# Local attention with its band mask added on VectorE, and an expert stage cut 10 to 6

### What does this kernel compute?

```python
def local_attention(q, k, v):            # 8 heads of 64, WINDOW = 64
    ...
    sim = jnp.einsum('bhwid,bhwjd->bhwij', bq, bk)
    mask = (i < j) | (i > j + WINDOW) | (j == -1)
    sim = jnp.where(mask, -jnp.finfo(sim.dtype).max, sim)
    attn = jax.nn.softmax(sim, axis=-1)
    out = jnp.einsum('bhwij,bhwjd->bhwid', attn, bv)
...
topk_p, topk_i = jax.lax.top_k(probs, TOP_K)      # 2 of 8 experts
...
for e in range(N_EXPERTS):
    h = new_gelu(xf @ Wfc[e] + bfc[e]) @ Wproj[e] + bproj[e]
    routed = routed + h * gate[:, e:e + 1]
return shared + routed
```

### What does the change do?

The mask products leave TensorE. VectorE adds a float32 band to the scores on their way from PSUM to the probabilities' buffer, takes the maxima there, and ScalarE works in place. For the first head the band's columns are reordered (the 128 own keys, then the 64 before them), so the two heads' 64 earlier keys stand side by side and are transposed together: three transposes instead of four. The first head's earlier values then have to be on partitions 0 to 63, and a DMA per 128 tokens copies them there. The score buffers come free when the band is added, not after the exponentials.

The last expert stage is cut into 10 and 6 sequences instead of 8 and 8: 47 and 31 tiles, and the first part's mixing is spread over the second part's tiles.

```diff
@@ local_attention_phase: PE @@
-                exped.wait(pe, b, 2 * (u - 1))
+                masked.wait(pe, b, u - 1)
...
-                for e in range(2):
-                    nc.tensor.matmul(PA[:, u % 2, e, c0:2 * P], net.ident_b[:], band[:, c0 - WINDOW:], start=True, stop=False)
+                c0 = 0 if t else WINDOW
                 for e in range(2):
                     rows = slice(e * DH64, (e + 1) * DH64)
-                    nc.tensor.matmul(PA[:, u % 2, e, c0:2 * P], qT[rows, par, hp, t * P:(t + 1) * P], kT[rows, par, hp, k0:(t + 1) * P],
-                                     start=False, stop=True).then_inc(scored.sem, 1)
+                    runs = [(c0, (t + 1) * P - SPAN + c0, SPAN - c0)] if e or not t else [(0, t * P, P), (P, t * P - WINDOW, WINDOW)]
+                    for to, k0, n in runs:
+                        mm = nc.tensor.matmul(PA[:, u % 2, e, to:to + n], qT[rows, par, hp, t * P:(t + 1) * P], kT[rows, par, hp, k0:k0 + n],
+                                              start=(to == c0), stop=(to + n == SPAN))
+                    mm.then_inc(scored.sem, 1)
...
+                if t:
+                    nc.tensor.transpose(PT[:, 0], flat[:, P:2 * P], ident)
                 for e in range(2):
-                    for kt in range(0 if t else 1, 2):
-                        tr = nc.tensor.transpose(PT[:, 2 * e + kt], prob[:, u % 4, e, kt * P:(kt + 1) * P], ident)
+                    tr = nc.tensor.transpose(PT[:, 1 + e], flat[:, 2 * P * e:2 * P * e + P] if t else prob[:, u % 4, e, WINDOW:], ident)
...
-                for kt in range(0 if t else 1, 2):
-                    for e in range(2):
-                        h = 2 * hp + e
-                        mm = nc.tensor.matmul(PO[e * DH64:(e + 1) * DH64, hp], v[:, par, t - 1 + kt, h * DH64:(h + 1) * DH64],
-                                              pt[:, u % 2, e, kt], start=(kt == 0 or t == 0), stop=(kt == 1),
-                                              tile_position=(0, e * DH64))
+                for e in range(2):
+                    h = 2 * hp + e
+                    mm = nc.tensor.matmul(PO[e * DH64:(e + 1) * DH64, hp], v[:, par, t, h * DH64:(h + 1) * DH64], pt[:, u % 2, 1 + e],
+                                          start=True, stop=(t == 0), tile_position=(0, e * DH64))
+                for e in range(2 if t else 0):
+                    half = slice(e * DH64, (e + 1) * DH64)
+                    of = v[half, par, t - 1, (2 * hp + 1) * DH64:(2 * hp + 2) * DH64] if e else vlow[:, par, t - 1, hp]
+                    mm = nc.tensor.matmul(PO[half, hp], of, pt[half, u % 2, 0], start=False, stop=True, tile_position=(e * DH64, e * DH64))
@@ ACT, exp @@
-                p_turned.wait(act, b, u - 3)
...
-                    nc.scalar.activation(prob[:, u % 4, e, c0:], PA[:, u % 2, e, c0:2 * P], ACT.Exp, bias=neg[:, u % 4, e:e + 1],
+                    nc.scalar.activation(prob[:, u % 4, e, c0:], prob[:, u % 4, e, c0:], ACT.Exp, bias=neg[:, u % 4, e:e + 1],
@@ DVE, maximum @@
-                nc.vector.tensor_reduce(neg[:, u % 4], PA[:, u % 2, :, c0:2 * P], AX, ALU.max, negate=True).then_inc(maxed.sem, 1)
+                p_turned.wait(dve, b, u - 3)
+                mask = band[:] if u >= PAIRS else band[:, 1:2, c0:].broadcast_to([P, 2, P])
+                nc.vector.tensor_tensor(prob[:, u % 4, :, c0:], PA[:, u % 2, :, c0:SPAN], mask, ALU.add).then_inc(masked.sem, 1)
+                masked.wait(dve, b, u + 1)
+                nc.vector.tensor_reduce(neg[:, u % 4], prob[:, u % 4, :, c0:], AX, ALU.max, negate=True).then_inc(maxed.sem, 1)
@@ SP @@
+                sp.dma_start(vlow[:, par, t], v[DH64:P, par, t].rearrange("p (h e n) -> p h e n", e=2, n=DH64)[:, :, 0]).then_inc(v_moved[t].sem, 16)
@@ token_experts_phase @@
-HT = 39
+FB = 10
...
+    tokens = [FB * NT, (B - FB) * NT]
+    starts = [0, FB * NT, TT]
+    tiles_of = [2 * P * n // TS + E8 - 1 for n in tokens]
...
-        C0 = HT + 5
-        CP = HN // 2
+        first_pairs = tokens[0] // 2
+        mix_at = {tiles_of[0] + 6 + j * 27 // 20: j for j in range(first_pairs)}
+        late = [j for i, j in mix_at.items() if i >= NX - 1] + list(range(first_pairs, TT // 2))
...
-                sp.wait_ge(scattered[t // HT], 16 * 2 * HN)
+                h = int(t >= tiles_of[0])
+                sp.wait_ge(scattered[h], 16 * 2 * tokens[h])
...
-                for lag in range(1, HN):
-                    nc.tensor.matmul(PK[:, :, lag:], ones[:], both[:, :, 0:HN - lag], start=False, stop=(lag == HN - 1))
+                for h in range(2):
+                    for lag in range(1, tokens[h]):
+                        nc.tensor.matmul(PK[:, starts[h] + lag:starts[h + 1]], ones[:], both[:, starts[h]:starts[h + 1] - lag],
+                                         start=False, stop=(h == 1 and lag == tokens[h] - 1))
```

More of the change, by code:

```diff
@@ L1578 @@
 TS = 256
-HT = 39
+FB = 10
 def token_experts_phase(net):
     nc, d, X, H = net.nc, net.d, net.X, net.H
-    HB, HN, NX = B // 2, TT // 2, 2 * HT
+    tokens = [FB * NT, (B - FB) * NT]
+    starts = [0, FB * NT, TT]
+    tiles_of = [2 * P * n // TS + E8 - 1 for n in tokens]
+    NX = sum(tiles_of)
+    STEPS = tokens[0] * P // TS
     gate = net.MOD[:, 3, 5]
@@ L1602, in token_experts_phase @@
         first = sb("first", [P, 2, E8])
-        step = sb("step", [P, 16])
+        step = sb("step", [P, STEPS])
         p = sb("p", [P, TT, E8])
@@ L1606, in token_experts_phase @@
         hot = sb("hot", [P, 2, TT, E8])
-        both = sb("both", [P, 2, HN, E8], BF16)
+        both = sb("both", [P, TT, E8], BF16)
         half = sb("half", [P, 2, E8], BF16)
@@ L1654, in token_experts_phase @@
         block = ctx.enter_context(nc.Block())
-        C0 = HT + 5
-        CP = HN // 2
+        first_pairs = tokens[0] // 2
+        mix_at = {tiles_of[0] + 6 + j * 27 // 20: j for j in range(first_pairs)}
+        late = [j for i, j in mix_at.items() if i >= NX - 1] + list(range(first_pairs, TT // 2))
         def mixes_at(i):
-            j = (i - C0) // 2
-            return j if (i - C0) % 2 == 0 and 0 <= j < CP else None
+            return mix_at.get(i) if i < NX - 1 else None
         def tile_of(n):
@@ L1736, in rank @@
                 pe.wait_ge(consts, 2)
-                pe.wait_ge(counted, 2)
-                PK = PT[:, 0].rearrange("p (h n e) -> p h n e", h=2, e=E8)
+                pe.wait_ge(counted, 3)
+                PK = PT[:, 0].rearrange("p (n e) -> p n e", e=E8)
                 nc.tensor.matmul(PK, tri[:], both[:], start=True, stop=False)
-                for lag in range(1, HN):
-                    nc.tensor.matmul(PK[:, :, lag:], ones[:], both[:, :, 0:HN - lag], start=False, stop=(lag == HN - 1))
+                for h in range(2):
+                    for lag in range(1, tokens[h]):
+                        nc.tensor.matmul(PK[:, starts[h] + lag:starts[h + 1]], ones[:], both[:, starts[h]:starts[h + 1] - lag],
+                                         start=False, stop=(h == 1 and lag == tokens[h] - 1))
                 nc.tensor.matmul(PT[:, 1, 0:2 * E8], ones[:], half[:].rearrange("p h e -> p (h e)"), start=True, stop=True).then_inc(ranked, 1)
@@ L1808, in _ @@
             down(NX - 1)
-            for j in range(CP, 2 * CP):
+            for j in late:
                 turn_back(j)
@@ L1870, in scatter @@
             def scatter(h):
-                for n in range(HN * h, HN * (h + 1)):
+                for n in range(starts[h], starts[h + 1]):
                     for c in range(2):
@@ L1879, in gather @@
             def gather(j):
-                written = HT * TS * (1 if j < CP else 2)
+                written = (tiles_of[0] if j < first_pairs else NX) * TS
                 if j >= 4:
@@ L1893, in _ @@
             for h in range(2):
-                pool.wait_ge(scattered[h], 16 * 2 * HN)
+                pool.wait_ge(scattered[h], 16 * 2 * tokens[h])
                 for r in range(2):
-                    pool.wait_ge(stored[r], 16 * ((HT * (h + 1) + 1 - r) // 2))
-                for j in range(CP * h, CP * (h + 1)):
+                    pool.wait_ge(stored[r], 16 * ((sum(tiles_of[:h + 1]) + 1 - r) // 2))
+                for j in range(starts[h] // 2, starts[h + 1] // 2):
                     gather(j)
@@ L1916, in _ @@
             nc.vector.tensor_scalar(below[:], iota, -float(E8), None, ALU.add)
-            nc.vector.tensor_scalar(step[:], kf[:, 1, 0:16], float(TS), None, ALU.mult)
+            nc.vector.tensor_scalar(step[:], kf[:, 1, 0:STEPS], float(TS), None, ALU.mult)
             nc.vector.memset(first[:, 0], 0.0)
-            nc.vector.memset(first[:, 1], float(HT))
+            nc.vector.memset(first[:, 1], float(tiles_of[0]))
             link(nc.vector.tensor_tensor(upto[:], iota.unsqueeze(1).broadcast_to([P, E8, E8]), iota.unsqueeze(2).broadcast_to([P, E8, E8]), ALU.is_le))
@@ L1937, in _ @@
                     link(nc.vector.scalar_tensor_tensor(p[:], hot[:, 0], -2.0, p[:], ALU.mult, ALU.add))
```

(98 more changed lines are left out.)

### Where does the old version spend its time?

The page is one execution under the profiler, slowest core; times in us unless marked ns, Lnnn a source line. Parts: engine busy times, 40 slices in busy tenths (PEclk is TensorE's granted clock), DMA queues, the critical chain, the costliest instruction groups (busy, mean ns, idle before and its releaser), DMA issues. The chain is left out here.

```text
span 6293.5 us, 119408 instructions
## 1 busy us (share of the span) xinstructions
PE 5131.4 (82%) x38233; PEld 2642.4 (42%) x38243; DVE 3537.1 (56%) x5646; ACT 3146.1 (50%) x7099; POOL 2550.6 (41%) x2162
## 2 busy tenths in 40 slices
PE   5999779788885999998799998967513799987994
PEld 2444334233342656563366564333311222224694
DVE  4777432376663656553466664544713898873243
ACT  1666633346563655563366565323301488784552
POOL 3332110222213877771488784000656323212635
PEclk7999989889996999999899999988755799997997
DMA  3344211143321000002000000000210333321232
GB/s 97 101 105 105 60 38 50 37 109 96 97 72 25 6 7 7 7 3 82 19 6 5 6 5 5 0 2 0 67 36 10 92 87 89 92 57 48 82 91 86
DMA packets 317739, 313.44 MB, mean 50 GB/s; under 512 B 85382, under 2 KB 242722, under 8 KB 315298
## 3 DMA queue, kind: packets, MB, share of 16 engines
q1 hardware_dynamic: 300834, 285.80, 16.8%
q0 software_dynamic: 16384, 20.69, 1.2%
HBM read 172.15 MB, written 136.32 MB: 49 GB/s over the span
## 5 line engine op out<-in xcount | busy, mean ns | idle before, releaser
L714 ACT ACTIVATE a_prob<-a_PB 128x512 f32<-128x512 f32 x2304 | 1252.2, 596 | 526.6 <-PE a_PB L590 397.6
L638 PE MATMUL a_PO<-a_prob,a_V 128*32 128x256 f32 (+3 forms) x8192 | 724.9, 427 | 20.1 <-ACT a_cn L687 19.8
L822 DVE TENSOR_REDUCE a_blocks<-a_PA 128x8 f32<-128x1024 f32 x512 | 608.7, 1216 | 134.1 <-PE a_PA L590 133.6
L825 DVE TENSOR_REDUCE a_neg<-a_PA 128x2 f32<-128x1024 f32 x512 | 592.0, 1215 | 53.7 <-PE a_PA L603 53.7
L603 PE MATMUL a_PA<-a_KS,a_QS 48*128 48x512 bf16 (+3 forms) x3072 | 477.1, 350 | 159.2 <-DVE a_blocks L822 46.9
L2395 DVE TENSOR_REDUCE f1a_neg<-f1a_PA 128x2 f32<-128x384 f32 (+1 forms) x512 | 267.3, 522 | 475.8 <-PE f1a_PA L2197 463.7
L2325 POOL TENSOR_TENSOR f1a_prob<-f1a_prob,f1a_inv 128x384 f32<-128x384 f32 (+1 forms) x512 | 394.7, 773 | 315.4 <-DVE f1a_inv L2399 315.4
L620 PE MATMUL a_PB<-a_QS,a_KS 51*128 51x512 bf16 (+3 forms) x3072 | 453.3, 332 | 69.2 <-ACT a_prob L714 41.7
L2289 ACT ACTIVATE f1a_pt<-f1a_PT 128x512 f32<-128x512 f32 (+1 forms) x512 | 278.6, 544 | 359.7 <-PE f1a_PT L2206 356.5
L2282 ACT ACTIVATE f1a_prob<-f1a_PA,f1a_neg 128x192 f32<-128x192 f32 (+1 forms) x1024 | 406.4, 405 | 95.4 <-DVE f1a_neg L2395 94.9
L603 PEld LDWEIGHTS a_PA<-a_KS,a_QS 48*128 48x128 bf16 x3072 | 119.8, 95 | 700.5 <-issue 338.0
(11 more groups left out here) (440 smaller groups left out, 10364.8 us busy)
## 6 DMA issues: line engine op xcount, KB each, us to landing
a_spill<-a_qkp SPq DMA_DIRECT2D x576, 128.0 KB, 2.4
a_QS<-a_spill SPq DMA_DIRECT2D x384, 96.0 KB, 2.6
a_KS<-a_spill SPq DMA_DIRECT2D x384, 96.0 KB, 2.7
a_raw<-a_cn SPq DMA_DIRECT2D x192, 72.0 KB
f_rows<-tokens_in SPq DMA_DIRECT2D x78, 128.0 KB
tokens_out<-f_rows SPq DMA_DIRECT2D x78, 128.0 KB
tokens_in<-f1g_zero SPq DMA_DIRECT2D x9, 1024.0 KB, 13.9
a_heads<-a_raw SPq DMA_DIRECT2D x32, 256.0 KB, 3.3
```

The lines of the kernel that those rows point to most:

```text
L638: mm = nc.tensor.matmul(PO[32 * j:32 * j + 32, first:last], V[:, par, t, 8 * e + pr], prob[:, k % st.ring, e, c + first - q0:c + last - q0 ...
L714: nc.scalar.activation(prob[:, k % st.ring, e], PB[:, ring_b.slot(0, ("b", s, e))], ACT.Exp, scale=scale).then_inc(pb_used, 1)
L822: nc.vector.tensor_reduce(to, of, AX, ALU.max).then_inc(pa_used, 1)
L825: nc.vector.tensor_reduce(neg[:, t, pr], PA[:, bank:bank + 2], AX, ALU.max, negate=True).then_inc(pa_used, 1)
```

### How long did it take before?

| | |
|---|---|
| time, median of 3 (lowest, highest) | 6291.6 us (6286.73, 6300.62) |
| profiled execution | 6295.31 us, span 6293.5 us |
| granted TensorE clock, mean | 0.895 |
| busy, share of the span | PE 82%, VectorE 56%, ScalarE 50%, GpSimd 41% |
| local attention, first and second time | about 2034 to 2830 us, 3055 to 3860 us |
| last stage: first tile's transpose, last store, end | 5899.5, 6198.8, 6293.5 us |

### Faster or slower?

Change in run time: +0.77%.

The changed kernel takes 6342.17 us against 6293.34 us (medians of 8 runs each): ratio 1.0077, 95% interval 1.0066 to 1.0088. It is slower by about 49 us, where 6190 us was forecast. The profiled execution took 6331.69 us, its span is 6329.9 us.

A forecast was written before the change was run, and what follows sets the result against it. TensorE was taken to set the pace in local attention: some 130 us saved less 40 us of waits gives about 90 us, plus about 12 us in the last stage; predicted 6190 us, range 6110 to 6245 us.

The forecast's parts named there:

- TensorE sets the pace, and VectorE and GpSimd have room: Local attention stages: TensorE busy 94.92 of 100 us, VectorE 60.48, GpSimd 78.39; VectorE goes over 80%, GpSimd to nearly 90%.
- 0.08 us a unit, 40 us in all, given back for waits: Local attention: value projection's waits for VectorE's rotation and a 0.55 us longer softmax chain cost 0.08 us a unit.
- The rival that the prediction named: VectorE's longer turn stalls each projection group, TensorE loses 0.35 us a unit, about 6320 us; slower overall had chance 0.06.
- 130 us less work on TensorE: Local attention: mask products and one transpose leave; 0.28 us saved a full unit, about 0.2 a short one.
- the 0.1 allowed: Local attention units: 0.1 us for split first-head scores and the context products' extra row-height change together.
- The last stage gains about 12 us: Last expert stage: TensorE waits some 8 us for the later first load; 16 fewer gathers at the end save about 21 us.

### Why was the prediction wrong?

The forecast was 100 us of gain; the kernel lost 49 us. The main cause of the loss is VectorE's added 0.55 us per unit (128 queries of two heads; 512 units in both stages). It stands in VectorE's queue ahead of the rotation of queries and keys, and TensorE's value projection writes a buffer that the rotation reads, so it waits for it. With the add taken out, and the rest of the change kept, the kernel took 6244.5 us instead of 6342.2: the add costs 98 us, more than TensorE's shorter work gives. Two steps of the forecast failed, by about as much each: the price of the waits, and the work that TensorE was to save.

- *TensorE sets the pace, and VectorE and GpSimd have room.* Right as a share of busy time, wrong as a reason. TensorE was idle only 163 us of 2070 in these stages, but 74.4 us of that were a wait for VectorE's rotation, so a delay of VectorE there counted. After the change TensorE idled 235 us, and that wait had grown to 157.1 us. The squares were done at 2509.90 us in one group, and the rotation started only at 2510.66, behind an add and a maximum.
- *0.08 us a unit, 40 us in all, given back for waits.* This step failed. TensorE's idle time alone grew by 72 us, 0.14 us a unit, and the lower clock behind the waits, an estimated 40 us more, was in no term. The rival that the prediction named, VectorE's turn stalling each projection group, had the right mechanism and too small a chance. That its 6320 us lies near the measured 6342 is in part luck: it set 0.35 us a unit of stalls, 179 us, against 130 us saved, and the trace shows 112 against 57.
- *The clock was left out.* After a wait of 1.73 us the value projection took 2.07 us, at a granted clock of 0.50, that is 1.2 instead of 2.4 GHz; after a wait of 0.79 us it took 1.12 us at 1.00. Ten groups waited over 2.4 us, as before the change. Of the other 118, 40 waited 1.0 to 1.73 us, and behind 29 of these waits the clock fell; behind the 78 shorter ones it never did. Before the change none waited more than 1.11 us, and it fell behind none. In the whole stretch TensorE was busy at 1.2 GHz for 193.2 us instead of 114.2. If half of that time is lost, as 2.07 against 1.12 us suggests, the growth costs 39.5 us; that is an estimate. The Trainium skill ("TensorE: Matmul & The Clock Gate", HAM oscillation — how this bites in real kernels) describes a loop whose waits, there for a DMA, put the clock back to half in every round; the trace here agrees in kind, with waits for VectorE and in 29 of 118 groups.
- *130 us less work on TensorE.* This step failed too: it was mis-sized. Reckoned at full clock (the time at 1.2 GHz counted half), TensorE was busy for 1849.6 us before and 1792.2 after, 57 us less. The mask products' 127 us left (0.25 us a unit), and the transposes fell by 41 us. The split scores cost 23 us and the context products, whose second half now runs with 64 rows, 56 us: 0.20 us a full unit instead of the 0.1 allowed. And 32 us that were in no term came in the projections, which nobody edited: from a group of their products to the next start it takes 0.09 us longer, now that a score product stands there and not a mask product. The same 32 us appear with the mask moved and four transposes kept (6326.6 us), so they come with the mask's move; why was not isolated. The three transposes with what they need are a loss by themselves, 41 us against 79; keeping four transposes made the stretch of the two stages 28 us shorter than the whole change did.
- *The last stage gains about 12 us.* Right in kind: the later first load cost 5.5 us, the 16 gathers fewer gave 21 us, and the split alone measured 6274.6 against 6293.1 us, about 18 us.

In sum over the two attention stages: 57 us of products saved, 72 us of new idle time and 40 us of products at the lower clock make 54 us more, the measured growth of the stretch (2070.0 to 2124.1 us). Idle and busy time are measured and must add up to it; how the busy time divides into the 57 and the 40 is the estimate. The forecast had 130 saved and 40 given back, so about half of the 144 us between lies in each of the two steps. Of the add's price, 90 us lie in this stretch: 56 us of idle time and, by the same estimate, 34 us of lower clock.

What order can and cannot mend was measured too. With the rotation moved ahead of the add, and not an instruction more or less, the kernel took 6306.2 us. The wait for the rotation fell to 106.8 us, as low as without any add (108.6), yet 62 us of the add's price remained. TensorE was idle 47 us more than without an add, 24 us of it in waits for another VectorE copy and some 19 us in smaller waits, and its products took 15 us longer, for which the trace shows no cause. A value projection with a buffer of its own, or later in TensorE's order, was not tried. The new DMA of the earlier values is no part of the loss: in the trace of the changed kernel nothing waits for it.

### What carries over to other kernels?

An engine at 60% busy is not free to take work from a neighbour at 95%: look for what the busy engine waits for, however little, and ask whether the work you move stands ahead of it in the other's queue. Price a new wait on TensorE twice, once as idle time and once as products at the lower clock behind it (here 72 and an estimated 40 us). Price products that leave by the starts of what then follows them: the mask products took 127 us, and their leaving made the projections 32 us longer. Time the two halves of a change apart: here the mask's move, the transposes and the expert split had effects of different sign.

### What did the hardware show that was not expected?

- The two context products of 64 rows, on their own rows and columns of TensorE, start together (2524.12 us), but the four instructions take 0.36 us, as long as the 0.37 us of the four 128-row ones ahead of them; before, eight in a row took 0.59 us. The Trainium skill ("TensorEngine Tiling (Array Packing)", Theoretical Speedup) gives up to 2 times for a small dimension of 64 or less; none of that is seen here. The trace shows 0.17 us of idle time of the weight loads at each such change of tile shape, which may be why.
- The clock fell behind waits of only 1.0 to 1.8 us, in steady stretches in which TensorE was busy for about 90% of the time and more, but not behind all of them: with the mask moved and four transposes kept, 23 of 30 waits of 1.75 to 1.78 us were followed by it, and none of the 12 of 1.21 to 1.27 us; without an add, 9 of 24 waits of 1.24 to 1.26 us were.
